# Row-wise loads of W and the first two x batches with their transposes on TensorE, 32-column weights for styles and norms, and a new order around the first full batch

**Profile.** How to read it: one execution, slowest core, us unless ns; L and a number is a source line. 1 busy time by engine, 2 the same in 40 slices (tenths; PEclk the granted TensorE clock), 3 DMA queues, 4 the chain that set the end, 5 groups by cost and what they waited for, 6 DMA issues and landing times.

```text
span 288.6 us, 4543 instructions
## 1 busy us (share of the span) xinstructions
PE 257.4 (89%) x1615; PEld 195.5 (68%) x1615; DVE 175.2 (61%) x323; ACT 190.1 (66%) x303; POOL 119.9 (42%) x134
## 2 busy tenths in 40 slices
PE   0399999796959869999999999999999999999991
PEld 0284855344837648787878777787878787878880
DVE  0265320610675287878786949796969787772443
ACT  0356352470474598979797869978778788797430
POOL 4001000003000525565748473748485757555750
PEclk9999799999977998999999999999999999999997
DMA  7999999999707704857566584699392925073555
GB/s 197 235 336 384 384 312 271 380 316 196 162 11 148 145 1 102 191 122 170 127 168 145 149 167 126 132 251 240 107 210 85 236 56 140 8 187 104 148 148 145
DMA packets 79867, 51.52 MB, mean 179 GB/s; under 512 B 3420, under 2 KB 79724, under 8 KB 79844
## 3 DMA queue, kind: packets, MB, share of 16 engines
q1 hardware_dynamic: 75568, 49.31, 66.2%
q10 hardware_dynamic: 4276, 1.92, 2.6%
HBM read 34.44 MB, written 16.78 MB: 177 GB/s over the span
## 4 chain that ended last, share of the span: by engine, by line
PE 79%; DMA 8%; ACT 6%; DVE 2%; issue 1%; ACTq 1%; SPq 1%; POOLq 0%; POOL 0%
PE y_ps L837 18%; PE y_ps L838 17%; PE y_ps L839 17%; DMA dec<-in_L_cond_W_dec_dram 6%; PE h_ps L785 5%; PE xt_ps L808 4%; PE y_ps L777 4%; DMA col_rows<-in_L_cond_bias_dram 3%; PE xt_ps L837 3%; PE xt_ps L839 2%; PE xt_ps L838 2%; PE r_ps L877 1%; PE r_ps L761 1%; ACT xm_hi L427 1%; ACT h_stack L343 1%
## 5 line engine op out<-in xcount | busy, mean ns | idle before, releaser
L837 PE MATMUL y_ps<-xm_hi,w_hi 128*128 128x512 f32 (+1 forms) x224 | 90.9, 406 | 4.7 <-ACT y L361 3.9
L838 PE MATMUL y_ps<-xm_lo,w_hi 128*128 128x512 f32 (+1 forms) x224 | 89.3, 399 | 0.0
L839 PE MATMUL y_ps<-xm_hi,w_lo 128*128 128x512 f32 (+1 forms) x224 | 89.1, 398 | 0.0
L717 POOL TENSOR_TENSOR y<-y,x1t 128x512 f32<-128x512 f32 x54 | 70.0, 1296 | 8.0
L711 POOL TENSOR_SCALAR y<-y 128x512 f32<-128x512 f32 x54 | 33.2, 615 | 87.6 <-ACT y L361 87.6
L506 DVE SCALAR_TENSOR_TENSOR xm_lo<-xt_ps,s_tab,xm_hi 128x512 fp32r<-128x512 f32 x56 | 40.8, 747 | 43.0 <-ACT xm_hi L427 43.0
L361 ACT ACTIVATE y<-y_ps,cols,d_tab 128x512 f32<-128x512 f32 x55 | 42.7, 780 | 29.4 <-PE y_ps L839 28.9
L837 PEld LDWEIGHTS y_ps<-xm_hi,w_hi 128*128 128x128 f32 x224 | 43.0, 192 | 17.9 <-ACT y L361 5.4
L839 PEld LDWEIGHTS y_ps<-xm_hi,w_lo 128*128 128x128 f32 x224 | 43.0, 192 | 9.5
L838 PEld LDWEIGHTS y_ps<-xm_lo,w_hi 128*128 128x128 f32 x224 | 43.1, 192 | 8.8
L527 DVE STREAM_TRANSPOSE z_blocks<-y 128x512 f32<-128x512 f32 x54 | 36.2, 686 | 7.0 <-POOL y L717 6.9
(11 more groups left out here) (117 smaller groups left out, 247.8 us busy)
## 6 DMA issues: line engine op xcount, KB each, us to landing
x_blocks<-in_x_dram SPq DMA_DIRECT2D x64, 256.0 KB, 4.7
dec<-in_L_cond_W_dec_dram SPq DMA_DIRECT2D x16, 960.0 KB, 12.2
out_dram<-z_blocks SPq DMA_DIRECT2D x52, 256.0 KB, 4.1
z_blocks<-in_L_cond_weight_dram ACTq DMA_DIRECT2D x4, 256.0 KB, 6.4
out_dram<-u_rows SPq DMA_DIRECT2D x4, 256.0 KB, 4.6
out_dram<-xt_early SPq DMA_DIRECT2D x4, 256.0 KB, 4.1
y<-in_L_cond_affine_w_dram SPq DMA_DIRECT2D x1, 512.0 KB, 5.0
out_dram<-z_blocks SPq DMA_DIRECT2D x4, 128.0 KB, 2.7
```

The lines of the kernel that those rows point to most:

```text
L717: eng.tensor_tensor(y[:, t, :], y[:, t, :], x1t[b % 2][:, t, :], ALU.add).then_inc(z_ready, 1)
L837: eng.matmul(bank[:, cols], w_hi[:, c, out_cols], xm_hi[b % 2][:, c, cols], start=c == 0, stop=False)
L838: eng.matmul(bank[:, cols], w_hi[:, c, out_cols], xm_lo[b % 2][:, c, cols], start=False, stop=False)
L839: last = eng.matmul(bank[:, cols], w_lo[:, c, out_cols], xm_hi[b % 2][:, c, cols], start=False, stop=c == CT - 1)
```

**Old kernel.**

| what | value |
|---|---|
| time, median of 3 runs | 289.05 us (288.19 to 292.02) |
| the profiled execution | 290.41 us, span 288.6 us |
| busy, share of the span | PE 257.4 us (89%), PEld 195.5 (68%), DVE 175.2 (61%), ACT 190.1 (66%), POOL 119.9 (42%) |
| chain of waits, by engine | PE 79%, DMA 8%, ACT 6%, DVE 2% |
| PE from 100 to 288 us | 179.38 us busy of 188.00, granted clock 0.98 |
| DMA packets | 79,867, of which 79,724 under 2 KB, 51.52 MB |
| first matmul of a y_ps tile, L837 | waits 3.9 us in all for ACT y, L361 |

**Reference program.**

```python
U = (cond @ W_dec + b_dec).reshape(16, 513, 30)        # W_dec: 256 x 15390, 15.8 MB
param = einsum('bik,kj->bij', U, V)                    # V: 30 x 512
x = x + einsum('bsd,bde->bse', x, param[:, :-1]) + param[:, -1][:, None]
styles = cond @ (affine_w / 16).T + affine_b           # 16 x 512
ws = weight[None] * styles[:, None]
dcoefs = rsqrt(sum(ws * ws, axis=2) + 1e-8)            # 16 x 512
y = einsum('blc,oc->blo', x * styles[:, None], weight) * dcoefs[:, None]
out = x + clip(y + bias, -256, 256)
```

**Modification.** W and the x of batches 0 and 1 are loaded with rows of 512 channels in one piece, one DMA each; before, a piece was 128 channels. TensorE transposes them by matmuls with the identity (turn_rows, 64 matmuls for each of the three), and VectorE or ScalarE take the result from PSUM where VectorE's own transposes stood. The styles and the norms are computed with the batch side as 32-column weights, four to the array, and come out with batches on the partitions, so VectorE turns each result once. The bias and affine_b loads are issued ahead of W's. The turns of U move from inside tile (1, 3) to inside tile (1, 2); tile (1, 3) gets the bank y_ps[1] and stands between next_h and add_rank of batch 2. VectorE, in place of ScalarE, copies x1 of batch 2, and turns all of batch 3 ahead of the split of batch 2. The late rank-30 work of batches 0 and 1 starts one step later. The load of x of batch 1 is issued one chunk earlier.

```diff
-    STACK_STEPS = [EARLY + e * (NT + 1) for e in range(EARLY)]
+    STACK_STEPS = [EARLY + 1 + e * (NT + 1) for e in range(EARLY)]
...
-        w_v = weight.rearrange("(n r) (a k) -> a r n k", r=Q, a=QUADS)
+        w_v = weight.rearrange("(t p) c -> p t c", p=P)
+        early_v = x.rearrange("b (t p) c -> b p t c", p=P)
...
+        def early_bank(e, t):
+            return y_ps[1][:, :] if (e, t) == LATE[-1] else xt_ps[:, t, :]
...
-            load_x(0)
-            eng.wait_ge(weight_loaded, 16 * QUADS)
+            eng.dma_start(early_rows[0], early_v[0]).then_inc(x_loaded[0], 16)
+            eng.wait_ge(weight_loaded, 16)
             for q in range(CHUNKS):
                 load_dec(q)
-                if q == 4:
-                    load_x(1)
+                if q == 3:
+                    eng.dma_start(early_rows[1], early_v[1]).then_inc(x_loaded[1], 16)
...
         @block.scalar
-            for a in range(QUADS):
-                eng.dma_start(w_blocks[quads[a], :, :], w_v[a]).then_inc(weight_loaded, 16)
             eng.dma_start(col_rows[0:CT, :]...)            # affine_b
             eng.dma_start(col_rows[CT:2 * CT, :]...)       # bias
+            eng.dma_start(w_rows, w_v).then_inc(weight_loaded, 16)
...
             def keep_w(c):
                 eng.wait_ge(w_turned, c + 1)
-                eng.activation(w_hi[:, c, :], w_t[:, c, :], ACT.Identity).then_inc(w_hi_done, 1)
+                eng.activation(by_tile(w_hi[:, c, :]), by_row(xt_ps[:, c, :]), ACT.Identity).then_inc(w_hi_done, 1)
             def square_w(c):
-                eng.activation(w_sq[:, c, :], w_t[:, c, :], ACT.Square).then_inc(w_squared, 1)
+                eng.wait_ge(w_lo_done, c + 1)
+                eng.activation(w_sq[:, c, :], xt_ps[:, c, :], ACT.Square).then_inc(w_squared, 1)
...
             copy_xt(EARLY, 0)
             keep_early_y(1, 2)
-            keep_early_y(1, 3)
             copy_xt(EARLY, 2)
             stack_h(EARLY)
...
             for c in range(CT):
                 split_one(EARLY, c)
-            keep_x1(EARLY, 0)
-            keep_x1(EARLY, 2)
+            keep_early_y(1, 3)
             stack_h(EARLY + 1)
...
         @block.vector
+            def keep_early_x(b, c):
+                eng.wait_ge(rows_turned, CT * b + c + 1)
+                eng.tensor_copy(xt_early[b][:, c, :], xt_ps[:, c, :]).then_inc(xt_turned, 1)
...
+            eng.transpose(turned[0], r_ps[:, 0:P]).then_inc(style_turned, 1)
...
             stack_h(EARLY)
-            turn_x(EARLY + 1, 0)
+            for c in range(CT):
+                turn_x(EARLY + 1, c)
             for c in range(CT):
                 split_x1(EARLY, c)
-            for c in range(1, CT):
-                turn_x(EARLY + 1, c)
+            for c in range(CT):
+                eng.tensor_copy(x1t[EARLY % 2][:, c, :], xt_ps[:, c, :]).then_inc(x1_kept, 1)
             stack_h(EARLY + 1)
...
         @block.tensor
+            keep_busy(12)
             eng.wait_ge(affine_loaded, 16)
...
+            def turn_rows(rows, c):
+                for t in range(NT):
+                    for a in range(QUADS):
+                        last = eng.matmul(xt_ps[quads[a], c, t * P:(t + 1) * P],
+                                          rows[:, t, a * P + c * Q:a * P + (c + 1) * Q], ident[:, :], start=t == 0,
+                                          stop=t == NT - 1, tile_position=(0, a * Q))
+                return last
+
+            eng.wait_ge(weight_loaded, 16)
+            for c in range(CT):
+                turn_rows(w_rows, c).then_inc(w_turned, 1)
+
             eng.wait_ge(affine_kept, MT)
-            for c in range(CT):
-                for m in range(MT):
-                    last = eng.matmul(r_ps[:, c * B:(c + 1) * B], affine_t[:, m, c * P:(c + 1) * P],
-                                      cond_t[:, m, 0:B], start=m == 0, stop=m == MT - 1)
+            for m in range(MT):
+                for a in range(QUADS):
+                    last = eng.matmul(r_ps[quads[a], 0:P], cond_t[:, m, :], affine_t[:, m, a * P:(a + 1) * P],
+                                      start=m == 0, stop=m == MT - 1, tile_position=(0, a * Q))
...
-            keep_busy(6)
+            eng.wait_ge(x_loaded[0], 16)
+            for c in range(CT):
+                eng.wait_ge(w_squared, c + 1)
+                turn_rows(early_rows[0], c).then_inc(rows_turned, 1)
             make_u(0)
             early_tile(0, 0)
             make_u(1)
             eng.wait_ge(w_squared, CT)
             eng.wait_ge(s_squared, 1)
-            for t in range(NT):
-                for c in range(CT):
-                    last = eng.matmul(r_ps[:, (CT + t) * B:(CT + t + 1) * B], w_sq[:, c, t * P:(t + 1) * P],
-                                      style_sq[:, c, :], start=c == 0, stop=c == CT - 1)
+            eng.wait_ge(style_turned, 1)
+            for c in range(CT):
+                for a in range(QUADS):
+                    last = eng.matmul(r_ps[quads[a], P:2 * P], style_sq[:, c, :], w_sq[:, c, a * P:(a + 1) * P],
+                                      start=c == 0, stop=c == CT - 1, tile_position=(0, a * Q))
...
             make_u(5)
+            eng.wait_ge(x_loaded[1], 16)
+            for c in range(CT):
+                eng.wait_ge(early_y_kept, NT if c == CT - 1 else c + 1)
+                turn_rows(early_rows[1], c).then_inc(rows_turned, 1)
+            make_u(6)
             early_tile(1, 0)
-            make_u(6)
             early_tile(1, 1)
             make_u(7)
-            early_tile(1, 2)
...
-            early_tile(1, 3, turns)
+            early_tile(1, 2, turns)
             next_h(EARLY)
+            early_tile(1, 3)
             add_rank(EARLY)
...
                 if b == EARLY:
                     next_h(EARLY + 1)
-                    late_h(0)
                     tile(b, 1)
+                    add_rank(EARLY + 1)
                     tile(b, 2)
-                    add_rank(EARLY + 1)
                     next_h(EARLY + 2)
                     tile(b, 3)
```

More of the change, by code:

```diff
@@ L72, in build @@
         w_lo = sb("w_lo", [P, CT, C], fp32r)
[L73 to L78, removed]
+        style_sq = sb("style_sq", [P, CT, BG])
+        d_tab = sb("d_tab", [P, CT, BG])
+        s_tab = sb("s_tab", [P, CT, BG])
         u_last = sb("u_last", [P, B])
@@ L87, in build @@
         z_blocks = [sb(f"z_blocks{n}", [P, TB, RUN]) for n in range(2)]
-        w_blocks = z_blocks[0]
+        w_rows = z_blocks[0][:, :, :].rearrange("p (t n) k -> p t (n k)", t=NT)
+        early_rows = [buf[:, :, :].rearrange("p (t n) k -> p t (n k)", t=NT) for buf in x_blocks]
         v_raw = z_blocks[1][:, 0:4, :].rearrange("p n k -> p (n k)")
         v_perm = z_blocks[1][:, 4:8, :].rearrange("p n k -> p (n k)")
-        w_t, w_sq = x1t[1], x1t[0]
+        turned = [z_blocks[1][:, 8 + n, :] for n in range(2)]
+        var, inv, newton = (z_blocks[1][:, 10 + n, :].rearrange("p (c b) -> p c b", c=CT) for n in range(3))
+        w_sq = x1t[0]
         affine_rows = y[:, 0:MT, :].rearrange("p a (t m) -> p (a t) m", m=MU)
@@ L136, in build @@
         style_done = sem("style_done")
+        style_turned = sem("style_turned")
         s_ready = sem("s_ready")
@@ L143, in build @@
         norm_done = sem("norm_done")
+        norm_turned = sem("norm_turned")
         norm_step = sem("norm_step")
@@ L164, in build @@
         early_y_moved = sem("early_y_moved")
+        rows_turned = sem("rows_turned")
         xt_turned = sem("xt_turned")
@@ L202, in build, with by_row, by_tile @@
         bdec_v = b_dec[0:C * K].rearrange("(a t j k) -> a j t k", a=QUADS, t=CT, k=K)
+        def by_row(o_cols):
+            return o_cols.rearrange("p (x t r) -> p x t r", x=QUADS, t=NT)
+        def by_tile(o_cols):
+            return o_cols.rearrange("p (t x r) -> p x t r", x=QUADS, t=NT)
         quads = [slice(a * Q, (a + 1) * Q) for a in range(QUADS)]
@@ L295, in _ @@
                 eng.wait_ge(affine_turned, m + 1)
-                eng.activation(affine_t[:, m, :].rearrange("m (t a j) -> m a t j", t=CT, a=QUADS),
-                               y_ps[m][:, :].rearrange("m (a t j) -> m a t j", t=CT, a=QUADS),
-                               ACT.Identity).then_inc(affine_kept, 1)
+                eng.activation(affine_t[:, m, :], y_ps[m][:, :], ACT.Identity).then_inc(affine_kept, 1)
             eng.wait_ge(v_zeroed, 1)
@@ L327, in keep_early_y @@
                 eng.wait_ge(early_y_done, NT * e + t + 1)
-                eng.activation(late_y[1][t] if e else y[:, t, :], xt_ps[:, t, :], ACT.Identity,
+                eng.activation(late_y[1][t] if e else y[:, t, :], early_bank(e, t), ACT.Identity,
                                bias=cols[:, CT + t:CT + t + 1], scale=d_tab[:, t, e:e + 1]).then_inc(early_y_kept, 1)
@@ L333, in copy_xt @@
                 if b == EARLY:
-                    eng.wait_ge(early_y_kept, NT * (EARLY - 1) + c0 + 2)
+                    eng.wait_ge(early_y_kept, NT * EARLY - 2 if c0 == 0 else NT * EARLY - 1)
```

(78 more changed lines are left out.)

**Forecast.** Loads were taken to bound the kernel up to 67.7 us, then a serial chain to batch 2, with TensorE 95% busy from 100 us. Terms -4.7 -2.3 +1 -1 = -7 us gave 281.5 us, range 276.5 to 286.5.

**Outcome.** Run time went down by 2.9%.

The changed kernel takes 281.8 us, the median of 4 runs (280.63 to 282.06), against 289.81 us for the kernel before beside it. The ratio is 0.971 (95% interval 0.964 to 0.979), so it is 2.9% faster. The profiled execution has a span of 280.3 us, 8.3 us less than that of before.

The account below looks back on a forecast made before the run.

Parts of the forecast that it names:

- The loads: Start, W and two batches of x: whole rows at full rate save some 4.5 to 5 us, if the last chunk follows.
- each of the three MB: W and two batches of x: one MB takes 4.4 us at about 240 GB/s, 2.7 at 384.
- short pieces: W and early x loads: in short pieces 220 and 255 GB/s at full DMA share, against a full rate of 384.
- TensorE can keep up: Load phase: three turnings of 64 matmuls, some 2.3 us each, add about 7 us; savings and over 5 us of waits offset.
- styles and norms: TensorE in the load phase: they lose most of their 3.60 and 3.67 us, about 6 us removed.
- The order: Behind the last chunk: tile (1, 3), 2.8 us, moves behind the h product and fills the 2.3 us stack wait, worth 2.3 us.
- ScalarE's two copies less: Around batch 2: ScalarE loses two copies of 1 us, which may return 1 us of the waits for y.
- VectorE's three transposes ahead of the split: Ahead of batch 2's split: three more VectorE transposes make it some 1 us late.
- A better clock in that tile: First tile of batch 2: a better clock gives perhaps 1 us more, beyond the sum.
- The strongest way to the other side: Start: turnings wait on ScalarE's and VectorE's PSUM copies, chunks release late, DMA gain is spent, order adds VectorE delay: 290 us.

Follow-up runs that it names:

- the front alone: Kernel before with the change's loads, TensorE turnings and norms up to the last chunk, old order behind it: 285.78 us, 0.981 of the kernel before.
- the order alone: Kernel before, its loads and VectorE turnings kept, with only the new order around batch 2: 284.83 us, 0.976 of the kernel before.
- The version that ran this tile at 0.57: Changed loads and turnings, old order except late rank-30 work one step later and batch 3's add_rank between tiles (2, 1) and (2, 2): 281.94 us, 0.968.

**Why the time fell as forecast, and where the sum was wrong.**

The prediction named 281.5 us, and 281.8 us were measured. The total held, but its terms did not: the order was worth three times what was forecast, less of the load gain than forecast was left behind the new order, and the two made up for each other. That the total came out within 0.3 us is in part luck. The main cause of the outcome is two gains: the loads take less time (with the new front alone the kernel took 0.981 of the time before), and the new order around the first full batch removes waits (alone 0.976). Within the order, the step that counts is most likely the earlier add_rank of batch 3, the product that adds the rank-30 part to that batch's x: it keeps ScalarE, and through it TensorE, from waiting.

**The loads, forecast at 4.5 to 5 us.** As the time of the last chunk this held, nearly to its size. In a version that turns each block by one transpose (its channels come in another order, the amount of work is the same) TensorE still waited for the last chunk of W_dec, until 63.44 us; before it was 67.75, so the chunk lands 4.3 us sooner. The front of the change with the old order behind it took 285.8 us against 291.7 us (ratio 0.981), 5.6 us by the ratio. Behind the new order it is worth less: the order alone took 0.976 of the time before, the whole change 0.971, and three versions of it with one piece undone or altered 0.965 to 0.968, so the front adds 1.3 to 3.1 us there.

Two things under this term were not as the prediction had them. The prediction gave each of the three MB the same saving. Up to 40 us the changed kernel had moved only some 0.3 MB more (237 against 220 GB/s in the first 12 us, 323 against 317 in the next 12, then 388 against 384); 1.2 MB came from 40 to 50 us, with 375 against 255 GB/s, where x of batch 1 was loaded before. And it put the low rate down to short pieces. The change also makes one DMA over 128 partitions of four over 32, and with x of batch 2 loaded in rows of 2 KB, but still by four DMAs of 32 partitions, the engines moved 223 GB/s from 58 to 62 us where they moved 204 with pieces of 512 bytes. The length of the pieces alone therefore gave little there, and no run shows which part of the gain is whose. The Trainium skill, "DMA: Bandwidth & Descriptors", Specifications, puts the smallest transfer for line rate at 512 bytes. Here neither 512 bytes nor 2 KB reached the full rate in DMAs of 32 partitions; what pieces of 512 bytes reach over all 128 partitions no run shows.

**"TensorE can keep up", with 2.3 us for each turning.** This step failed. The 2.3 us came from the product with U, 32 records in 1.1 us, taken for 32 matmuls; but the product is 16 matmuls in the program, each with two records, and the 64 matmuls of a turning leave 128. W took 3.70 us. With x of batch 0 at 5.5 us and x of batch 1 at 4.7 us, partly at a lower clock, the three take 14 us in place of 7; with the clock up throughout, as in the front alone, they take 11. Two pauses of 2.7 and 2.5 us stand in them that no semaphore explains. In the profiled execution of the changed kernel TensorE was so late that it no longer waited for the last chunk: that chunk's product began at 66.58 us, some 3 us behind the 63.44 us of the version with one transpose per block, and ended only 0.4 us sooner than before. With the clock up behind the pauses, as when the front stood alone, it began at 64.12. With styles and norms the forecast held: they fell from 3.60 and 3.67 us to 0.44 and 0.87.

**The order, forecast at 2.3 us (minus 2.3, plus 1, minus 1).** This step failed too, in size and in mechanism. The order alone, with the old loads, took 284.8 us against 291.7 us, a ratio of 0.976 or 7.1 us. The forecast saw the tile that fills the wait for the stack and left out what an earlier add_rank of batch 3 does. Before, that product stood behind tile (2, 2), which itself waited 1.2 us for y; ScalarE idled 3.0 us for it, and ScalarE's copies and splits of batch 3 then held back the y of tile (2, 2), so that the first tile of batch 3 waited 2.75 us and ran at the low clock: 0.43 us per matmul in place of 0.23. In the changed kernel, with that product one tile earlier, the waits of 3.9 us for y are gone. The new front with only this and the late rank-30 work one step later took 281.9 us (0.968), as the whole change did, though the stack wait of 2.3 us stood and the first full tile ran at the low clock. The change with the late work put back in its old step took 280.6 us (0.965), with 0.57 us of waits for y, so the late work's new place is not needed. Not tried was add_rank moved with nothing else, nor the late work alone; that add_rank is the cause is read from these two runs and from ScalarE's row, and is not shown by itself.

**ScalarE's two copies less, forecast at 1 us.** Failed: with ScalarE copying x1 of batch 2 again the kernel took 282.3 us (0.966), and no wait for y came back.

**VectorE's three transposes ahead of the split, forecast at plus 1.** Held in kind, at half the size: from add_rank to tile (2, 0) it took 2.54 us in place of 2.04, and TensorE waited 1.43 us in place of 0.78. **A better clock in that tile, "perhaps 1 more"**: under-sized. The tile took 2.97 us in place of 5.42, since the granted clock was 1.00 and not 0.51; but what that is worth in the total no run shows. The version that ran this tile at 0.57 was no slower at the end; its h product of batch 2 had started at 73.84 us, 2.5 us ahead of the changed kernel's.

**Why the parts do not add up.** Front alone 5.6 us and order alone 7.1 us make 12.7, and the whole gave 8.4 by its own comparison; three versions of it with one piece undone or altered gave 9.2 to 10.3 beside the same kernel before as the parts. So 2.4 to 4.3 us are missing, with intervals of some 2 us on each number. A tile less between the last chunk and the h product of batch 2 does not bring the product forward once the chunk comes early: VectorE first turns x of batch 2, whose load is issued behind the chunks, then works on U, and TensorE waited for it 0.8 us in the order alone and 1.9 to 2.2 us in three versions with the new front. With ScalarE copying again the last chunk's product began at 62.91 us, 3.7 us ahead of the changed kernel's, yet the h product of batch 2 started at 76.53 against 76.37, and the two executions took 282.7 and 282.1 us. With the new front, the version without the filled wait started that product at 73.84 us, 11.6 us behind the start of the last chunk's product, and one with it at 74.39, 12.0 us behind. That the landing of x is the outermost cause of this was not shown: a version that loads this x in whole rows too (its tokens and channels come in another order) took 281.85 us, but in its profiled execution TensorE was late and the wait did not occur.

**The strongest way to the other side** was copies out of PSUM that hold the turnings back until chunks are released late, at 290 us. The first part shows in small: the first early tile came 1.3 us later than before. The first chunk's buffer came free about as much later, but from 18 to 24 us the DMA engines moved 380 GB/s (358 before), so no load was held up by it.

**What to carry to other kernels.**

Look in an engine's row for the one product that another engine idles for, and ask whether it can go ahead of work that is itself waiting; here one such move seems to be worth more than filling the visible wait. Count the instructions in the program, not the records in the trace, when a small matmul's cost is taken over to new code. When two changes shorten the same stretch, look for the third engine that both will then wait for: their gains alone do not add. When a load gets both longer pieces and fewer DMAs, change one at a time before the gain is put down to the pieces.

**What the runs showed of the hardware.**

At a full DMA share, loads of x by four DMAs of 32 partitions moved 204 GB/s in pieces of 512 bytes and 223 GB/s in rows of 2 KB (58 to 62 us, changed kernel and the version with x of batch 2 in whole rows). Stretches with chunks of W_dec and x in rows of 2 KB by one DMA over 128 partitions moved 375 to 390 GB/s (30 to 50 us, changed kernel). So the partitions that one DMA covers, or the number of DMAs, seem to have weighed more here than the piece; these two were not separated.

A float32 matmul leaves two records in these traces, and a 128 x 128 transpose one: a turning by 64 matmuls shows as x128, one by 16 transposes as x16. At the full clock they took 3.70 and 1.97 us.

TensorE paused for 2.1 to 2.7 us inside two of the three turnings, with no semaphore to explain it, in the whole change, with the front alone and with x of batch 2 in whole rows; three other versions of the same front had only one such pause, of 1.5 to 2.3 us. In all six the first pause stands behind the 43rd record of the turning of x of batch 0, and where there is a second it stands behind the 95th of that of batch 1, so the pauses belong to places in the row of instructions. In the changed kernel the DMA view of 14 to 18 us, in which the first pause falls, has this row (queue, kind: packets, MB, share):

```profile
q8 instruction: 1, 0.02, 1.9%
```

The stretch of 51 to 55 us with the second pause has such a packet too, and the stretches of 10 to 14, 18 to 22 and 55 to 59 us have none; one from 22 to 26 us came without a pause. With 16 transposes in place of 64 matmuls for each turning, which is 144 matmuls and as many weight loads less, the pauses were gone. That a stream of very short instructions outruns its own loading while the DMA queues are full fits this, but it is argued, not shown. The Trainium skill, "Runtime: NRT & Kernel Launch", Instruction fetch mechanics, says that instructions come in blocks of 16 KB by the engine's own DMA queue and that this is mostly hidden; the 0.02 MB of the packet agree with the block, and if the reading is right, it was not hidden here.

What follows such a pause is not the same in each execution. From 18 to 24 us the granted clock was 0.72 in the changed kernel and 1.00 with the front alone, whose instructions are the same up to there; TensorE had paused for 2.7 and 2.1 us. Between these two executions the last chunk's product moved by 2.5 us.
